# The local transformer by pairs of tiles on every compute engine, with q's second projection product behind the output projection

**Trace summary.** The page is one execution under the profiler, slowest core; times in us unless marked ns, Lnnn a source line. Parts: engine busy times, 40 slices in busy tenths (PEclk is TensorE's granted clock), DMA queues, the critical chain, the costliest instruction groups (busy, mean ns, idle before and its releaser), DMA issues. The chain is left out here.

```text
span 3774.2 us, 106557 instructions
## 1 busy us (share of the span) xinstructions
PE 2763.9 (73%) x41202; PEld 1955.3 (52%) x41203; DVE 2892.7 (77%) x5796; ACT 2966.5 (79%) x5772; POOL 770.7 (20%) x522
## 2 busy tenths in 40 slices
PE   5366666655666666568888888888888888888886
PEld 3144444444444444445666666566566656666654
DVE  5899988999998989877667776677676767767773
ACT  3899999999999999937777777677677767777773
POOL 0000000000000000023443333334334333343330
PEclk7555656666556556579999999999999999999998
DMA  0000000000000000012222222222222222122221
GB/s 22 6 7 7 7 7 7 7 7 7 7 7 7 7 6 7 3 63 52 56 60 66 51 55 64 57 56 53 64 58 52 65 52 59 48 69 54 58 49 35
DMA packets 93449, 134.94 MB, mean 36 GB/s; under 512 B 32496, under 2 KB 34544, under 8 KB 92784
## 3 DMA queue, kind: packets, MB, share of 16 engines
q1 hardware_dynamic: 93168, 131.76, 14.1%
HBM read 20.49 MB, written 1.05 MB: 6 GB/s over the span
## 5 line engine op out<-in xcount | busy, mean ns | idle before, releaser
L423 ACT ACTIVATE junk_act<-scores,points 128x1024 bf16<-128x1024 f32 x512 | 581.0, 1139 | 21.1 <-DVE points L500 21.1
L358 PE MATMUL ps<-k_stack,q_stack 72*128 72x512 bf16 x512 | 232.1, 572 | 423.5 <-DMA k_stack<-k_parts 229.8
L371 PE MATMUL ps<-q_stack,k_stack 72*128 72x128 bf16 x2048 | 408.9, 288 | 180.4 <-ACT exps_t_a L438 176.9
L1496 ACT ACTIVATE exps_b<-ps,less_max,rnorm_q_scaled 128x64 f32<-128x64 f32 x1536 | 465.5, 442 | 6.3 <-DVE less_max L1649 4.2
L1164 POOL TENSOR_TENSOR k_cos<-k_normed,rotary_scaled 128x1024 f32<-128x1024 f32 x96 | 226.3, 2358 | 1058.7 <-PE ps L1262 1029.2
L373 PE MATMUL ps<-minus_ident,drops 128*128 128x128 bf16 x2048 | 412.3, 289 | 0.0
L371 PEld LDWEIGHTS ps<-q_stack,k_stack 72*128 72x128 bf16 x2048 | 274.4, 135 | 257.4 <-issue 243.0
L1244 PE MATMUL ps<-w_qkv,x_tile 128*128 128x512 f32 x768 | 368.9, 604 | 23.2 <-DMA w_o<-b_wo 16.0
L438 ACT ACTIVATE exps_t_a<-ps 128x512 f32<-128x512 f32 x512 | 282.4, 589 | 98.2 <-PE ps L373 98.1
L470 DVE TENSOR_SCALAR_CACHE_REDUCE scores<-ps 128x1024 f32<-128x1024 f32 x256 | 309.6, 1218 | 36.2 <-PE ps L358 35.8
L657 POOL COPY v_head<-v_a 128x64 f32<-128x64 f32 x32 | 7.6, 238 | 1559.1 <-PE ps L386 1528.9
(11 more groups left out here) (207 smaller groups left out, 6631.3 us busy)
## 6 DMA issues: line engine op xcount, KB each, us to landing
v_windows<-v_tok SPq DMA_DIRECT2D x1536, 64.0 KB
w_qkv<-b_wqkv SPq DMA_DIRECT2D x18, 512.0 KB, 3.6
q_stack<-q_parts SPq DMA_DIRECT2D x288, 16.0 KB
k_stack<-k_parts SPq DMA_DIRECT2D x288, 16.0 KB
w_o<-b_wo SPq DMA_DIRECT2D x6, 512.0 KB, 3.5
w<-b_w SPq DMA_DIRECT2D x6, 341.0 KB, 3.0
w<-b_w SPq DMA_DIRECT2D x6, 192.0 KB, 2.7
x<-x_t SPq DMA_DIRECT2D x1, 1024.0 KB, 4.9
```

The source lines that it names most:

```text
L358: mm = nc.tensor.matmul(ps[:, BANK * (2 * (j % 2) + h):BANK * (2 * (j % 2) + h + 1)], qs[:, n % SLOTS, P * j:P * (j + 1)], ks[:, n % SLOTS ...
L371: nc.tensor.matmul(out, ks[:, n % SLOTS, P * c:P * (c + 1)], qs[:, n % SLOTS, P * j:P * (j + 1)], start=True, stop=False)
L423: nc.scalar.activation(junk_a[:, j % 2, :], S[:, g, j, :], ACT.Sign, bias=at, accum_out=cnt[:, g, k, j:j + 1]).then_inc(s_ct, 1)
L1496: ins = nc.scalar.activation(pe_[:, h, :], ps[:, at:at + 2 * WIN], ACT.Exp, bias=less[:, h:h + 1], scale=rq[:, t % 2, h:h + 1])
```

**Starting point.**

| What | Value |
|---|---|
| Median of 3 runs | 3770.98 us (3770.62 to 3773.71) |
| The profiled execution | 3776.06 us |
| Its span | 3774.2 us |
| TensorE busy | 2763.9 us, 73% of the span |
| VectorE busy | 2892.7 us, 77% |
| ScalarE busy | 2966.5 us, 79% |
| GpSimd busy | 770.7 us, 20% |

**Computes.**

```python
q = l2norm(q) * qs;  k = l2norm(k) * ksc            # 16 heads of 64
q = q * cos * scale + rotate_half(q) * sin * scale
k = k * cos / scale + rotate_half(k) * sin / scale
out = local_attention(q, k, v)                      # windows of 32 tokens, one window back
...
for i in range(6):
    x = attn_layer(shift_tokens(x), Wqkv[i], q_scale[i], k_scale[i], Wo[i]) + x
    x = ffn_layer(shift_tokens(x), ln_g[i], ln_b[i], W1[i], b1[i], W2[i], b2[i]) + x
```

**Change tried.** TensorE runs q's projection of a tile in two halves, the second behind the output projection. Its waits before the turned probabilities are divided between the two halves of that step. GpSimd, ScalarE and VectorE loop over pairs of tiles, as TensorE did, with addresses computed from the loop's counter. A tiny exponential stands on ScalarE ahead of the copies of the turned context in even tiles. On VectorE the third gating product moves between the products for q's rotation, and the addition to the stream ahead of two layer norm steps in odd tiles. The rotary table is scaled again for every tile, and its scales are loaded a few tiles later in a layer.

```diff
+        def pairs(eng, prologue, pair):
+            FIRST, LAST = 3, ALL // PAIR - 2
+            prologue()
+            for u in range(FIRST):
+                pair(u)
+            with eng.Fori(FIRST, LAST) as u:
+                pair(u)
+            for u in range(LAST, GROUPS_B + 4):
+                pair(u)
...
# SyncE
+                    if t == 6:
+                        sp.wait_ge(s_rot, 4 + TILES * l + QT)
+                        sp.sem_inc(M["passed"], 1)
+                        weights_scales(l + 1 if more else l)
...
-                    if t == 1 and more:
-                        sp.wait_ge(s_rot, 4 + 8 * l)
-                        sp.sem_inc(M["passed"], 1)
-                        weights_scales(l + 1)
...
# GpSimd
-                    if within(l, t) and t % TILES >= QT and within(l, t + QT):
-                        next_rotary(l + t // TILES, t % TILES)
+                    if exists(u, d + QT):
+                        next_rotary(u, d)
...
-                layers(pool, prologue, period)
+                pairs(pool, prologue, pair)
...
# TensorE
-                def project(u, d, which):
+                def project(u, d, which, halves=(0, 1)):
...
-                    for i in (2 * which, 2 * which + 1):
+                    for i in (2 * which + half for half in halves):
                         mm = nc.tensor.matmul(ps[:, BANK * i:BANK * (i + 1)], xst[:, p, :],
                                               w_qkv[:, BANK * i:BANK * (i + 1)], start=True, stop=True)
-                    mm.then_inc(s_q, 1)
+                    if 1 in halves:
+                        mm.then_inc(s_q, 1)
...
+                def turn_probs(u, d, side_used):
+                    n = tile(u, d)
+                    pe.wait_ge(s_e, 2 + 2 * n + 1)
+                    pe.sem_inc(M["passed"], 1)
+                    if exists(u, d - 1):
+                        pe.wait_ge(s_yo, n + 1)
                         pe.sem_inc(M["passed"], 1)
-                        turn(PT_, u, d, lambda c: pe_[:, 2 * c:2 * c + 2, :], (i,))
+                    turn(PT_, u, d, lambda c: pe_[:, 2 * c:2 * c + 2, :], (0,))
+                    for s, k, m in side_used:
+                        pe.wait_ge(s, m + 1 + k)
+                        pe.sem_inc(M["passed"], 1)
+                    pe.wait_ge(s_e, 2 + 2 * n + 2)
+                    pe.sem_inc(M["passed"], 1)
+                    turn(PT_, u, d, lambda c: pe_[:, 2 * c:2 * c + 2, :], (1,))
...
-                        if within(u, d + 3):
-                            project(u, d + 3, 0)
+                        if exists(u, d + 3):
+                            project(u, d + 3, 0, (0,))
...
                             project_out(u, d - 1)
-                        if within(u, d - 1):
-                            pe.wait_ge(s_yo, n + 1)
-                            pe.sem_inc(M["passed"], 1)
-                        for s, k, m in side_used:
-                            pe.wait_ge(s, m + 1 + k)
-                            pe.sem_inc(M["passed"], 1)
-                        if within(u, d):
-                            turn_probs(u, d)
+                        if exists(u, d + 3):
+                            project(u, d + 3, 0, (1,))
+                        if exists(u, d):
+                            turn_probs(u, d, side_used[:1] if d else side_used[-1:])
                             probs_v(u, d)
...
# ScalarE
-                    for lo, sh in ((0, 1), (64, 0)):
-                        nc.scalar.copy(xst[lo:lo + 64, t % 2, :],
-                                       xa[lo:lo + 64, t % TILES // QT, at + sh:at + sh + P]).then_inc(s_xst, 1)
+                    for lo, sh in ((0, 1), (64, 0)):
+                        src = xa[lo:lo + 64, ds(b, 1), ds(at + sh, P)].rearrange("p b t -> p (b t)")
+                        nc.scalar.copy(xst[lo:lo + 64, d % 2, :], src).then_inc(s_xst, 1)
...
+                        if exists(u, d + 3):
+                            stage(u, d + 3)
+                        if d == 0 and behind(u, 3) is not None:
+                            nc.scalar.activation(warm[:], M["eps"][:], ACT.Exp)
+                        if exists(u, d - 1):
+                            turned_out(CT_, u, d - 1, lambda c: ct[:, c, :])
...
-                layers(act, prologue, period)
+                pairs(act, prologue, pair)
...
# VectorE
+                    if between is not None:
+                        hidden(between, 2)
...
-                    if even and three is not None:
-                        hidden(three, 2)
...
+                        if ahead:
+                            rotated_q(u, d + 2, three if even else None)
...
+                        if exists(u, d - 1):
+                            added(u, d - 1)
+                        if not even and two is not None:
+                            normed(two)
...
-                    if within(l, t - 1):
-                        added(l, t - 1)
...
-                layers(dve, prologue, period)
+                pairs(dve, prologue, pair)
```

More of the change, by code:

```diff
@@ L1051, in layers, with ring_count, emptied_by_pair, exists @@
                 period(DEPTH - 1, t)
+        tile = lambda u, d: PAIR * u + d
+        def ring_count(table, step, what, u, d):
+            if isinstance(u, int):
+                return table[what, tile(u, d)]
+            return table[what, TILES + d] - step * TILES + step * PAIR * u
+        def emptied_by_pair(what, u, d, i):
+            return ring_count(PLACE, 10, what, u, d) + i + 1 + CREDIT
+        def exists(u, d):
+            return not isinstance(u, int) or 0 <= tile(u, d) < ALL
+        def filled_by_pair(what, u, d, i):
+            return ring_count(FILLS, 8, what, u, d) + i + 1 + 2
+        def behind(u, k):
+            return u - k if not isinstance(u, int) or 0 <= u - k < GROUPS_B else None
+        def layer(u, d):
+            return (tile(u, d)) // TILES
+        def pairs(eng, prologue, pair):
[7 more added lines that the diff above has]
+                pair(u)
         with nc.Block() as block:
@@ L1143, in _ @@
                 layers(sp, prologue, period)
-                for s in s_wq + (s_wv, s_wo, s_sc):
+                for s in s_wq + (s_wv, s_wo):
                     sp.wait_ge(s, 16 * DEPTH)
+                sp.wait_ge(s_sc, 16 * (DEPTH + 1))
                 sp.wait_ge(s_wf, 64 * DEPTH)
@@ L1168, in rotated_k @@
                             rs[:, :, H2 * a:H2 * (a + 1)], kn[:, :, H2 * (1 - a):H2 * (2 - a)],
[L1169 removed]
+                            rot_l[:, 3, ds(tile(u, d) % QT, 1), H2 * a:H2 * (a + 1)].to_broadcast([P, BH, H2]),
                             ALU.mult).then_inc(s_sin, 1)
@@ L1172, in rotated_k, with next_rotary, layer_normed @@
                     nc.gpsimd.tensor_tensor(rs[:], rs[:], rc[:], ALU.add).then_inc(s_rk, 1)
-                def next_rotary(l, t):
-                    pool.wait_ge(s_sc, 16 * (l + 2))
+                def next_rotary(u, d):
+                    pool.wait_ge(s_sc, 16 * layer(u, d + QT) + 16)
                     pool.sem_inc(M["passed"], 1)
-                    nc.gpsimd.tensor_tensor(rot_l[:, :, t % QT, :], rot[:, :, t % QT, :], scales[:],
+                    at = lambda x: x[:, :, ds(tile(u, d) % QT, 1), :].rearrange("p a q e -> p (a q) e")
+                    nc.gpsimd.tensor_tensor(at(rot_l), at(rot), scales[:],
                                             ALU.mult).then_inc(s_rot, 1)
-                def layer_normed(l, t, m):
-                    pool.wait_ge(s_wf, 64 * (group_layer(l, t, 2) + 1))
+                def layer_normed(m):
+                    pool.wait_ge(s_wf, 64 * (m // GROUPS_L) + 64)
                     pool.wait_ge(s_rd, m + 1)
@@ L1200, in prologue, with pair @@
                     rotated(0, 1)
[L1202 to L1207, removed]
-                layers(pool, prologue, period)
+                def pair(u):
+                    for d in range(PAIR):
+                        m = behind(u, 2)
+                        if d == 1 and m is not None:
+                            layer_normed(m)
+                        if exists(u, d + 2):
+                            rotated(u, d + 2)
@@ L1210, in _ @@
+                pairs(pool, prologue, pair)
             @block.tensor
             def _(pe):
[L1212 to L1230, removed]
                 def free(what, u, d, i):
-                    pe.wait_ge(s_c, emptied(what, u, d, i) - 2)
-                def project(u, d, which):
+                    pe.wait_ge(s_c, emptied_by_pair(what, u, d, i) - 2)
+                def project(u, d, which, halves=(0, 1)):
                     n, p = tile(u, d), d % 2
-                    if d % PAIR == 0:
+                    if d % PAIR == 0 and 0 in halves:
@@ L1239, in project @@
                         pe.wait_ge(s_wq[which], 16 * layer(u, d) + 16)
                         pe.sem_inc(M["passed"], 1)
-                    pe.wait_ge(s_xst, 2 * n + 2)
-                    pe.wait_ge(s_qn, 2 * n + which + 1)
```

(159 more changed lines are left out.)

202 lines of the change are left out of this document (63 added, 139 removed).

**Estimate beforehand.** A chain passing from engine to engine, about 42.7 us per pair of tiles, was taken as the bound, no engine being full. 1.9 us over about 46 pairs make 87: 3771 - 87 - 22 + 13 = 3675 us, range 3620 to 3735.

**Outcome.** Faster: a run takes 2.7% less time than it did.

| What | Before | After |
|---|---|---|
| Median | 3770.8 us | 3670.4 us (3663.34 to 3676.3) |
| Ratio | | 0.9733, 95% interval 0.971 to 0.9756 |
| Span of the profiled execution | 3774.2 us | 3673.6 us |
| First to last scores of the six layers | 2002.2 us | 1905.5 us |
| Even interval, median of 42 in the middle | 19.91 us | 19.30 us |

An interval runs from the first product of a tile's scores to that of the next tile, by their starts in the timeline; an even one begins with an even tile. The layers account for 96.7 of the 100.6 us between the spans. Summed over the layers, the odd intervals give back 51.7 us and the even ones 45.1 us. In the kernel before, three even intervals, where the loops over layers turn back, took 27.11, 28.14 and 27.98 us, 23.5 us above three of 19.9 us; after, none does. That leaves 21.6 us for the other even tiles. "Turned" means transposed, by TensorE.

A forecast was written before the change was run, and what follows sets the result against it.

The forecast's parts named there:

- The odd tile, 0.9 us: Odd tiles: an earlier addition to the stream and fewer waits ahead of the first half were to save 0.9 us.
- The even tile, 1.0 us: Even tiles: earlier exponentials, and an earlier addition with q's second product filling the wait, were to save 1.0 us.
- the addition comes earlier and the product fills this wait: Even tile: q's second product, about 0.94 us, behind the output projection, was to fill the turned probabilities' 1.26 us wait.
- The earlier table load: Even tile, ScalarE: loading the 1.28 us exponential table during idle time was to start the exponentials some 1.0 us earlier.
- The turns of the loops, 22 us: Layer loop turns, VectorE idle 5.75 us: four turns lengthening their pairs by some 5.5 us each were to go, saving 22 us.
- registers, 13 us: Short loops on three engines: addresses from registers and 43 turns were to cost about 0.3 us a pair, 13 us.
- The other side: ScalarE and VectorE pay the loop turn at every pair: 43 pairs lose up to 5 us each, about 3800 us; slower 0.09.

**Why the prediction was right.**

**The main cause.** The change made the kernel 2.7% faster, 3770.8 to 3670.4 us, above all because TensorE stands still for less time before it turns the probabilities. On VectorE the addition to the stream now precedes two layer norm steps, so in odd tiles it ends 0.81 us earlier after the scores (8.83 to 8.02 us). And TensorE waits only for what the first half of its step needs, so it follows the addition's end by 0.28 us instead of 0.83 us in odd and 0.93 us in even tiles, although the waits that stood behind the addition's had all been met. With the earlier addition and the new waits alone on the old kernel the time was 3710.9 us, 57 us less; with them alone undone in the new kernel it was 3741.0 us, 71 us more. The gain was forecast as 96 us and was 100 us.

**The odd tile, 0.9 us.** It was to gain by the earlier addition and by fewer waits ahead of the first half. This was right in mechanism, and small in size. The odd interval between two tiles' scores fell by 0.82 us in the median (21.64 to 20.82 us), but by 1.19 us in the mean (22.02 to 20.83 us). What the sum left out is the clock: before, 16 of 42 odd intervals took 22.2 to 22.9 us at a granted clock of 0.92 to 0.93, because TensorE went on at the lower of its levels after idling up to 1.97 us. With the idle time gone the granted clock between 2400 and 3300 us rose from 0.97 to 1.00, and the long intervals disappeared. The Trainium skill, "TensorE: Matmul & The Clock Gate", in its Part 1 on the clock gate, describes a clock that is set by how busy the engine has been; the traces agree, with 0.97 before and 1.00 after.

**The even tile, 1.0 us.** Too large: 0.61 us in the median, and gained in another way than forecast. It was to come from exponentials 1.0 us earlier and from an earlier addition, with q's second product filling the wait for it. The exponentials did start 1.28 us earlier after the scores (6.23 to 4.95 us). The step that failed is "the addition comes earlier and the product fills this wait": the addition started 9.51 us after the scores before and 9.55 us after. The output projection started only 0.35 us earlier (7.53 to 7.18 us), although 0.9 us of q's product had been taken from ahead of it, because TensorE then idled 1.03 us for the copies of the turned context, now behind the table load. And the addition, which had followed the projection's end by 0.03 us, followed it by 0.42 us, because in the short loops VectorE computes its addresses between the wait and the addition; with the loops over layers put back it was 0.03 us again, and no such instruction stands there. The 0.61 us come from the waits: TensorE turned the probabilities 0.28 us after the addition's end instead of 0.93 us. q's second product does nothing here. With q's projection whole again, ahead of the output projection, the probabilities were turned 0.28 us after the addition as well, and the even interval was the same 19.30 us. The earlier exponentials were needed all the same: with the earlier addition and the new waits alone on the old kernel the even tile gained only 0.3 us, because the second half of the probabilities waited for the exponentials.

**The earlier table load.** It is worth 33 us: without it the kernel took 3703.6 us. Without the early load the table is loaded only when the row maximum is there, for 1.28 us, and that moves the even interval by 0.33 us alone; 0.8 us more came in about two tiles of three, where TensorE went on at 1.2 GHz after 1.34 us idle. The Trainium skill, "ScalarE: Activation LUTs", section "What ACT_TABLE_LOAD costs", gives about 1283 ns for the load and 1380 ns for a drain beside it. The load's 1.28 us agree; no drain shows, since in the old kernel the load ended at 2625.34 and the exponentials began at 2625.36.

**The turns of the loops, 22 us, and registers, 13 us.** The sizes nearly hold and the reading did not. The turns had taken 23.5 us in the old trace, at three turns and not four. But with the loops over layers put back into the new kernel it took 3664.75 us, not to be told from the time with short loops. The turns then cost 12.4 us, and the short loops had cost about 0.2 us in every pair (0.42 us more in the even tile, 0.21 us less in the odd one), some 9 us in 43 pairs. The 0.3 us a pair of the forecast stood on no row of the old trace; the even tile's share is the address computation behind the addition's wait. Net, the loops gave nothing that can be measured.

**q's divided projection.** It was counted inside the even tile, where it does nothing. It works in the odd tile: with the projection whole again the odd interval was 21.24 us instead of 20.82 us and the time 3691.3 us, so the split gives 21 us. Yet the old kernel with the earlier addition and the new waits alone reached 20.89 us in odd tiles with a whole projection. There the addition followed the output projection's end by 0.03 us, in the new kernel with the whole projection by 0.42 us. The split thus makes up for the address computation of the short loops: with it the projection ends before VectorE is free, and the addition follows VectorE's own step without a gap.

**The other side.** The fear was that ScalarE and VectorE would pay a layer's turn, up to 5.75 us, at every pair. VectorE paid 0.44 us. The Trainium skill, "Runtime: NRT & Kernel Launch", section "Instruction fetch mechanics", says that a taken branch whose target lies outside the small instruction memory makes the engine fetch it before it can go on, and that TensorE's memory is four times that of most engines. The traces agree in kind: VectorE idled 5.43 to 5.75 us at the turn of sixteen tiles and 0.44 us at that of two, TensorE not visibly at its own, and one instruction queue moved 174 packets before, 89 after, and 172 with the loops over layers put back.

```profile
q14 instruction: 174, 1.43, 0.1%
```

```profile
q14 instruction: 89, 0.73, 0.1%
```

That the sum came out within 5 us is in part luck. The terms for even and odd tiles, less that for registers, made 74 us together, and the trace gave 73.3 us (21.6 and 51.7): the even term was too large, by a step that did not happen, and the odd one too small, by a clock that was not in it.

**What to carry to other kernels.**

Where several engines pass one tile along, look first at the hand-over that ends the longest idle time: put the producer's needed step ahead of steps that nobody waits for, and give each half of the consumer only its own waits. Put nothing between the wait that is met last and the step itself: other waits, though already met, and computed addresses delayed it here by 0.3 to 0.65 us. Idle time of TensorE can cost twice, once as waiting and once as a lower clock afterwards; two values of one repeated interval are the sign of it. Work moved into an idle gap is free only if the gap is still there once the other edits have been made.

**What the runs showed of the hardware.**

- Idle times of TensorE of 1.3 to 2.0 us ahead of one step in every second tile were followed in some of these tiles by work at 1.2 GHz (eight transposes in up to 1.97 us instead of 1.09 us): 16 of 42 in the kernel before, 26 of 42 without the early table load, 8 of 42 with the old place of the addition and the old waits. With the addition alone put back, 1.18 us idle in every odd tile went without it (21.57 us with one value).
- Waits that are already met cost time where they stand behind the one that is met last. TensorE started 0.28 us after the addition's end with none behind (four kernels), 0.58 and 0.67 us with two, and 0.83 and 0.93 us with three in the kernel before.
- Two register instructions for addresses between a wait and its step on VectorE made the step follow the output projection by 0.42 instead of 0.03 us.
- VectorE idled 5.43 to 5.75 us at the turns of the old loops over layers, and 3.03 to 3.08 us at those of the loops over layers put back into the new kernel. Why these are shorter stays open.
- With GpSimd's scaling of the rotary table just begun, VectorE's sum for q's rotation took 1.71 us in odd tiles instead of the 1.23 us of even ones, and the addition stands behind it in VectorE's order. That the one held up the other is read from their coincidence. Moving the scaling was not tried.

```profile
2620.29 1.23 DVE L1604 TENSOR_TENSOR q_rotated<-q_sin,q_cos 128x1024 f32<-128x1024 f32 x1
...
2638.53 0.74 POOL L1200 TENSOR_TENSOR rotary_scaled<-rotary,qk_scales 128x256 f32 x1
...
2638.64 1.71 DVE L1604 TENSOR_TENSOR q_rotated<-q_sin,q_cos 128x1024 f32<-128x1024 f32 x1
```
